# Two transformer layers on one core: first-batch weights in two parts, and the expert tiles' rows looked up in three tables from the last attention batches on

## The diff under test

1. **Start.** The Q/K/V weights come in two transfers of 256 KB; ACT and DVE handle each part by itself. POOL clears `qs` and `ks` behind the first `rstd`. Batch 0's rotation is done by DVE (`rope_0`). The `_lo` parts of the output and shared weights move from DVE to POOL. Batch 0's maxima use three banks, and step 0 has an order of its own, `STEP_0`, in which `front` of batch 1 comes at the end.
2. **End of phase A.** Steps 8 to 10 are replaced by the string `DRAIN`: A is `attend` of batch 7; t, w: T and W of batch 6; s, u: S of batches 5 and 6; T, W, S: those of batch 7; X, Y, Z: three tables; G: the gathers of the first three tiles; M: a slot of the tile pipeline. Table X takes the 17 full tiles that batches 0 to 5 fill for certain, Y the next 4 (batches 0 to 6), Z the remaining 18. 14 of the 44 tile slots stand in `DRAIN`, 8 of them ahead of Z.
3. **Queues.** SP loads 17 token-number lists behind X, 4 behind Y, and from tile 12's store on 8 at once and then one per store. POOL's gathers stand in the tile slots, three tiles ahead. ACT issues three of the weight transfers at the end of batch 7's `attend`, the others in `prep`.
4. **Prep.** The `wb_lo` splits go from DVE to POOL, the rows where tokens find results are worked out from three tables (five products on POOL, nine small operations on DVE). The tile pipeline's up products write bank pair P and its down products bank pair C (they were the other way round), since C is still in use.

```diff
+def full_tiles(batches):
+
+    return -(-(batches * S * TOPK - EXPERTS * (P - 1)) // P)
+
+
+TABLE_FROM = (0, full_tiles(6), full_tiles(7), NTILE)
...
+IDS_AT, AHEAD = 12, 3
+DRAIN = "AsAtAtAsAtsAssAsAwAsAwXAwAuAuAuAu" + "GTuTuTuYWMWMMWMSMSMSSMSMSZSMMMMMM"
...
+FREE_BANKS = (0, 1, 2, 0, 1, 2, 0, 1, 2, 0, 1, 2, 0, 1, 2, 0)
...
+STEP_0 = "QQQQQQQFFFFQFQLFLFLF"
...
+            *streams, table, ready, tiles = streams
...
-            for step in range(-1, BATCHES + 3):
+            last = BATCHES - 1
+            for step in range(-1, BATCHES):
                 live = {c: stream[c](step - lag) for c, lag in LAGS.items() if 0 <= step - lag < BATCHES}
-                for c in PATTERN_A:
+                for c in STEP_0 if step == 0 else PATTERN_A:
                     if c in live:
                         next(live[c])
+            drain = {"A": stream["A"](last), "t": stream["T"](last - 1), "T": stream["T"](last), "w": stream["W"](last - 1), "W": stream["W"](last),
+                     "s": stream["S"](last - 2), "u": stream["S"](last - 1), "S": stream["S"](last),
+                     "X": table(0), "Y": table(1), "Z": table(2), "G": ready(), "M": tiles}
+            for c in DRAIN:
+                next(drain[c])
...
-            sp.dma_start(wa_raw[:, 0:O_UP], w_a[:, 0:O_UP]).then_inc(c_in["qkvo"], 16)
+            for k in range(KD):
+                c = slice(k * 512, (k + 1) * 512)
+                sp.dma_start(wa_raw[:, c], w_a[:, c]).then_inc(qkv_in[k], 16)
...
+            late = h_d[(BATCHES - 2) * S:, :].rearrange("(p n) d -> p (n d)", p=P)
+            sp.dma_start(late, pT[0][:, :]).then_inc(id_zero, 16)
...
+            def table_ids(k, a, z):
+                sp.wait_ge(m_tab, k + 1)
+                for i in range(2):
+                    sp.wait_ge(scat[i], 16 * TOPK * NT * len(range(i, BATCHES - 2 + k, 2)))
+                for i in range(a, z):
+                    load_ids(i)
...
+            mid_out(BATCHES - 3)
+            rows_out(BATCHES - 2)
+            table_ids(0, *TABLE_FROM[0:2])
+            mid_out(BATCHES - 2)
+            rows_out(BATCHES - 1)
+            table_ids(1, *TABLE_FROM[1:3])
...
+                if i == 9:
+                    mid_out(BATCHES - 1)
+                if i == IDS_AT:
+                    table_ids(2, TABLE_FROM[2], TABLE_FROM[2] + 8)
+                if i >= IDS_AT and TABLE_FROM[2] + 8 + i - IDS_AT < NTILE:
+                    load_ids(TABLE_FROM[2] + 8 + i - IDS_AT)
+                rows_back(i)
...
+                if b == 0:
+                    for i, c in enumerate((slice(O_WO, O_UP), slice(O_UP, W_A))):
+                        pool.wait_ge(wa_hi_r, KD + i + 1)
+                        ops.tensor_tensor(wa_lo[:, c], wa_raw[:, c], wa_hi[:, c].bitcast(F32), ALU.subtract).then_inc(wa_rest_lo, 1)
...
+            def fetch(i):
+                k = next(k for k in range(3) if i < TABLE_FROM[k + 1])
+                if i in TABLE_FROM:
+                    pool.wait_ge(h_out, 16 * (BATCHES - 2 + k))
                 if i >= 4:
                     pool.wait_ge(m_ps, i - 3)
                 pool.wait_ge(ix_in[i % 4], 16 * (i // 4 + 1))
                 ops.indirect_dma_start(xt[i % 4][:, :], None, h_d[:, :],
                                        bass.IndirectOffsetOnAxis(ap=tb_x[:, i:i + 1], axis=0)).then_inc(m_in[i % 4], 16)
+
+            def ready():
+                pool.wait_ge(a_qkv, at(BATCHES, NT, 0))
+                for i in range(AHEAD):
+                    fetch(i)
+                yield
+
+            def tiles():
+                for s in range(M_SLOTS):
+                    if s + AHEAD < NTILE:
+                        fetch(s + AHEAD)
+                    yield
...
+                pool.wait_ge(m_tab, 4)
+                for i in range(5):
...
+                if b == BATCHES - 1:
+                    act.dma_start(wb_raw[:, :], w_b).then_inc(c_in["b1"], 16)
+                    act.dma_start(t12[:, :], tern12).then_inc(c_in["b2"], 16)
+                    act.dma_start(cs1[:, :], rope1).then_inc(c_in["b4"], 16)
...
-            def weights(i, a, z):
-                split(wa_raw[:, a:z], wa_hi[:, a:z], wa_lo[:, a:z], wa_hi_r, i, wa_lo_r)
+            def weights(k):
+                c = slice(k * 512, (k + 1) * 512)
+                split(wa_raw[:, c], wa_hi[:, c], wa_lo[:, c], wa_hi_r, k + 1, wa_lo_r)
...
+            def rope_0(t):
+                dve.wait_ge(a_raw, t + 1)
+                t1, t2 = (u[:, :].rearrange("p (h e j) -> p h e j", e=2, j=8) for u in (rt1, rt2))
+                cos = cosr[:, 0, t].rearrange("p h (o j) -> p h o j", o=1).broadcast_to([P, 24, 2, 8])
+                sin = cosr[:, 1, t]
+                src = raw[t][:, :].rearrange("p (h e j) -> p h e j", e=2, j=8)
+                ops.tensor_tensor(t1, src, cos, ALU.mult)
+                ops.tensor_tensor(t2[..., 0, :], src[..., 1, :], sin, ALU.mult)
+                link(ops.tensor_tensor(t2[..., 1, :], src[..., 0, :], sin, ALU.mult))
+                ops.tensor_tensor(src[..., 0, :], t1[..., 0, :], t2[..., 0, :], ALU.subtract)
+                ops.tensor_tensor(src[..., 1, :], t1[..., 1, :], t2[..., 1, :], ALU.add).then_inc(a_rope, 1)
+                dve.wait_ge(a_rope, t + 1)
...
-                if b == 1:
-                    weights(2, O_WO, O_UP)
-                    weights(3, O_UP, W_A)
...
+            def table(k):
...
+                link(ops.scalar_tensor_tensor(out=cnt, in0=base[:, :], scalar=0.0 if k == 2 else float(P - 1), in1=base0,
+                                              op0=ALU.subtract, op1=ALU.subtract))
...
+                    if s in TABLE_FROM[0:3]:
+                        pe.wait_ge(m_tab, TABLE_FROM.index(s) + 1)
```

More of the change, by code:

```diff
@@ L557, in shared @@
                 yield
-            phase_a(front, project, first, attend, tail, output, shared)
-            pool.wait_ge(m_tab, 1)
-            pool.wait_ge(h_out, 16 * BATCHES)
-            for i in range(NTILE):
+            def table(k):
[4 more added lines that the diff above has]
+                    pool.wait_ge(h_out, 16 * (BATCHES - 2 + k))
                 if i >= 4:
@@ L569, in _, with prep @@
                                        bass.IndirectOffsetOnAxis(ap=tb_x[:, i:i + 1], axis=0)).then_inc(m_in[i % 4], 16)
+            def ready():
[7 more added lines that the diff above has]
+                        fetch(s + AHEAD)
+                    yield
+            def prep():
+                n = BATCHES * TOPK * NT
+                pool.wait_ge(m_tab, 4)
+                for i in range(5):
+                    ops.tensor_tensor(row_e[:, i * n * EXPERTS:(i + 1) * n * EXPERTS].rearrange("p (n e) -> p n e", e=EXPERTS),
+                                      r_eq[:, :].rearrange("p (n e) -> p n e", e=EXPERTS),
+                                      tb_v[:, i * EXPERTS:(i + 1) * EXPERTS].rearrange("p (o e) -> p o e", o=1).broadcast_to([P, n, EXPERTS]),
+                                      ALU.mult).then_inc(m_pick, 1)
+                    yield
+                for i in range(4):
+                    c = slice(i * 512, (i + 1) * 512)
+                    pool.wait_ge(q_hi, i + 1)
+                    ops.tensor_tensor(wb_lo[:, c], wb_raw[:, c], wb_hi[:, c].bitcast(F32), ALU.subtract).then_inc(q_lo, 1)
+                    yield
+            slots = tiles()
+            phase_a(front, project, first, attend, tail, output, shared, table, ready, slots)
+            phase_m(slots, prep)
             def gather(b):
@@ L656, in front @@
                 if b == 1:
[L657 to L659 removed]
+                    act.wait_ge(c_in["shared"], 64)
+                    for c in (slice(O_WO, O_UP), slice(O_UP, W_A)):
+                        ops.activation(wa_hi[:, c], wa_raw[:, c], ACT.Copy).then_inc(wa_hi_r, 1)
                 yield
@@ L782, in prep @@
                         yield
-            phase_m(tiles, prep)
+                act.wait_ge(c_in["b4"], 32)
+                ops.activation(br_h[:, :], br_f[:, 0:4 * D], ACT.Copy).then_inc(setup_r, 1)
+                ops.activation(sel_r[:, :], br_f[:, 4 * D:4 * D + P], ACT.Copy).then_inc(setup_r, 1)
+                yield
+            slots = tiles()
+            phase_a(front, project, first, attend, tail, output, shared, table, ready, slots)
+            phase_m(slots, prep)
             turns = itertools.count(1)
@@ L1290, in scores @@
                 a, g, h = u // 4, u // 2 % 2, u % 2
-                before = [i for i in range(u) if FIRST_BANKS[i] == FIRST_BANKS[u]]
+                banks = first_banks(b)
+                before = [i for i in range(u) if banks[i] == banks[u]]
                 if before:
                     pe.wait_ge(a_max, at(b, 16, before[-1] + 1))
-                elif FIRST_BANKS[u] < 2 and b >= 1:
+                elif banks[u] < 2 and b >= 1:
                     pe.wait_ge(a_exp, at(b, 16, 0))
@@ L1416, in shared, with table, ready @@
                 yield
```

(10 more changed lines are left out.)

301 lines of the change are left out of this document (166 added, 135 removed).

## The computation

```python
x = L0_attn_x                                    # (8, 256, 256), float32
x = x + _L0_attn_ref(_layernorm(x), W_Q, W_K, W_V, W_O)       # 16 heads, 8 KV heads, rotary, softmax
x = x + _L0_ffn_ref(_layernorm(x), gate_w, router_bias, W1, W3, W2, sw1, sw3, sw2)
x = x + _L1_attn_ref(_layernorm(x), W_in, b_in, W_out, b_out) # linear attention
x = x + _L1_ffn_ref(_layernorm(x), w1, w2, w3)                # ternary weights
...
    scores = jax.nn.sigmoid(logits)              # in _L0_ffn_ref: 2048 tokens, 8 experts
    _, idx = jax.lax.top_k(scores + router_bias[None, :], 2)
...
    y = jnp.einsum('eth,ehd->etd', jax.nn.silu(h1) * h3, W2)   # experts, hidden 176
    out = jnp.einsum('etd,te->td', y, gate_full) # only the two chosen experts count
    return out + shared                          # shared: a dense expert, hidden 352
```

## Where the time went without the edit

| what | value |
|---|---|
| median of 3 runs (lowest, highest) | 705.36 us (703.39, 705.97) |
| profiled execution: span from first to last instruction | 697.6 us |
| median less that span (what lies around the span) | 7.8 us |
| PE busy | 524.6 us, 75% |
| DVE busy | 414.6 us, 59% |
| ACT busy | 278.3 us, 40% |
| POOL busy | 272.7 us, 39% |
| mean granted clock of PE | 0.909 |

### Its profile

The page is one execution under the profiler, slowest core; times in us unless marked ns, Lnnn a source line. Parts: engine busy times, 40 slices in busy tenths (PEclk is TensorE's granted clock), DMA queues, the critical chain, the costliest instruction groups (busy, mean ns, idle before and its releaser), DMA issues.

```text
span 697.6 us, 10415 instructions
## 1 busy us (share of the span) xinstructions
PE 524.6 (75%) x3562; PEld 423.7 (61%) x3562; DVE 414.6 (59%) x1005; ACT 278.3 (40%) x586; POOL 272.7 (39%) x384
## 2 busy tenths in 40 slices
PE   3276878888888988887652579999067898988866
PEld 2153545656565756564542479899056787877766
DVE  2443556757675766564424367976156787876642
ACT  2404454555546463615200247555022334333322
POOL 3606160736364545403022433432477544533200
PEclk9656989999999999989976699999679999999998
DMA  7500000010101010101000374444611011100000
GB/s 293 232 0 17 2 16 16 27 37 17 47 1 48 1 47 2 46 1 47 15 16 16 119 262 106 107 111 104 205 38 54 9 38 46 47 15 16 1 16 30
DMA packets 31347, 39.56 MB, mean 57 GB/s; under 512 B 9632, under 2 KB 27552, under 8 KB 30400
## 3 DMA queue, kind: packets, MB, share of 16 engines
q1 hardware_dynamic: 26016, 25.31, 10.9%
q0 software_dynamic: 4432, 9.33, 5.3%
q10 hardware_dynamic: 848, 4.26, 1.6%
HBM read 27.25 MB, written 11.51 MB: 56 GB/s over the span
## 4 chain that ended last, share of the span: by engine, by line
PE 54%; DVE 20%; ACT 11%; DMA 6%; issue 4%; POOL 3%; ACTq 2%; SPq 0%; DVEq 0%; POOLq 0%
PE bank_c L1301 5%; PE bank_s L1201 4%; ACT pT L705 3%; DVE nmx L909 3%; PE bank_p L1201 3%; PE bank_s L1332 3%; PE bank_g L1205 3%; PE bank_c L1205 3%; PE bank_c L1283 3%; PE bank_g L1207 2%; PE bank_c L1206 2%; PE bank_g L1206 2%; PE bank_c L1207 2%; DMA tb_x<-row_ids 2%; PE bank_p L1569 2%
## 5 line engine op out<-in xcount | busy, mean ns | idle before, releaser
L705 ACT ACTIVATE pT<-bank_s 128x512 f32<-128x512 f32 x128 | 69.5, 595 | 39.7 <-PE bank_s L1332 39.3
L909 DVE TENSOR_REDUCE nmx<-bank_c 128x2 f32<-128x512 f32 x80 | 55.1, 689 | 40.6 <-PE bank_c L1301 36.3
L568 POOL DMA_INDIRECT xt<-h_rows,tb_x x39 | 38.0, 975 | 64.1 <-DMA tb_x<-row_ids 56.2
L1301 PE MATMUL bank_c<-kT,qT 64*128 64x256 f32 x160 | 42.6, 348 | 25.0 <-DVE nmx L909 20.2
L472 POOL TENSOR_TENSOR rt<-raw,rope_sb 128x384 f32<-128x384 f32 x16 | 16.1, 1004 | 115.0 <-ACT raw L644 101.9
L1301 PEld LDWEIGHTS bank_c<-kT,qT 64*128 64x128 f32 x160 | 25.4, 198 | 49.2 <-DVE nmx L909 37.9
L850 DVE TENSOR_TENSOR mh_lo<-bank_s,mh_hi 128x512 fp32r<-128x512 f32 (+1 forms) x42 | 27.3, 651 | 37.0 <-ACT mh_hi L634 36.8
L1332 PE MATMUL bank_s<-qT,kT 64*128 64x512 f32 x128 | 36.9, 514 | 10.1 <-ACT pT L705 6.0
L577 POOL DMA_INDIRECT yg<-y_rows,row x32 | 31.5, 983 | 22.0 <-DMA y_rows<-yt 13.4
L1580 PE MATMUL bank_c<-w3q,fT_hi 128*128 128x256 f32 x96 | 27.3, 316 | 13.2 <-DVE fT_lo L850 13.2
L1283 PE MATMUL bank_c<-pT,vv 128*32 128x256 f32 x512 | 35.1, 393 | 1.3 <-ACT pT L705 1.2
(11 more groups left out here) (278 smaller groups left out, 1763.7 us busy)
## 6 DMA issues: line engine op xcount, KB each, us to landing
y_rows<-yt SPq DMA_DIRECT2D x39, 128.0 KB, 2.3
we_raw<-in_w_e SPq DMA_DIRECT2D x4, 1216.0 KB, 13.8
xL<-in_x SPq DMA_DIRECT2D x8, 256.0 KB, 3.0
xW<-in_x SPq DMA_DIRECT2D x8, 256.0 KB, 2.8
h_rows<-hB SPq DMA_DIRECT2D x8, 256.0 KB
x_mid<-xW SPq DMA_DIRECT2D x8, 256.0 KB, 2.2
xB<-x_mid SPq DMA_DIRECT2D x8, 256.0 KB, 4.2
out_y<-xB SPq DMA_DIRECT2D x8, 256.0 KB, 2.1
```

The lines of the kernel that those rows point to most:

```text
L568: ops.indirect_dma_start(xt[i % 4][:, :], None, h_d[:, :], bass.IndirectOffsetOnAxis(ap=tb_x[:, i:i + 1], axis=0)).then_inc(m_in[i % 4], 16)
L705: ops.activation(probs(a, h, tc), bS[h], ACT.Exp).then_inc(a_exp, 1)
L909: ops.tensor_reduce(dst, first_bank(u).rearrange("p (st n) -> p st n", st=NT), AX.X, ALU.max, negate=True).then_inc(a_max, 1)
L1301: ins = nc.tensor.matmul(first_bank(u)[:, st * S:(st + 1) * S], qT[r, q0:q0 + P], kT[r, a * S:(a + 1) * S], start=True, stop=True)
```

## On the chip

The edit saved 3.6% of the run time.

| | before | changed |
|---|---|---|
| median of the timed runs | 704.38 us (703.02 to 705.97) | 680.06 us (676.42 to 682.11) |
| ratio, 95% interval | | 0.9639 [0.9607, 0.9671] |
| span of the profiled execution | 697.6 | 678.4 |

The change is 24.3 us faster by the medians. The forecast was 36.8 faster, at 668.6. The time lies inside the range, near its upper end, so a third of the expected gain is missing. The question is where it went.

What follows compares the result with a forecast made beforehand. The prediction took PE to bound the tiles and a chain the hole before them. Terms -6.6, -29.0 and -1.2 sum to -36.8: span 697.6 becomes 660.8, plus 7.8 around it gives 668.6 us; range 656 to 682.

Steps and rivals of the forecast that it cites:

- rival 1: Drain: its tile slots gain nothing, only table and transfers are saved; 678.6 us, chance 0.15.
- the start's -10: Start: the end of its estimate if ACT's weight copies come 3 us earlier than assumed.
- case 3: End of phase A: T of batch 7 is not late by table X, 6 us; 662.6 us, chance 0.13.
- What bounds the kernel: PE bounds the expert tiles; the hole from 355 to 392 us is a chain, not work; another hole is the start.
- Start, -6.6: Batch 1's first product starts at 42.3 instead of 48.89 us, held behind POOL's `wa_lo`; ends -10 and -3.
- the row on POOL beside DVE: Start: half 1's rotation on DVE, overlapping POOL's stacking, would lose about 1.0 us, making the start -5.6.
- End of phase A, -29.0: Drain: tile 8's up product starts at 384.9 instead of 413.90 us; ends -35 and -19.
- Rival 2: Drain: ACT's 2.7 MB of weights meet the first gathers, the chain ends 4 us later; 672.6 us, chance 0.2.
- Tiles 8 to 38, -1.2: Tiles: -2.5 for weight transfers no longer meeting them, +1.3 for SP's eight loads delaying stores; ends -4 and +6.
- Gather and phase B, 0: Behind the tiles: gather and phase B keep their order, so no change in time.
- 5: Drain: SP reaches the loads behind table X late, so tiles cannot start early; near 679 us, chance 0.02.
- 4: Tiles: pauses in each slot keep PE at half clock, up to 2.12 us more per slot; up to 743 us, chance 0.03.

Runs made afterwards that it cites:

- before_control: The kernel before, unchanged, profiled a second time (span 705.2) and timed against itself: 705.72 us, ratio 0.9992.
- slots_behind: The changed kernel with all 14 tile slots of the drain behind table Z and the last S: 697.24 us, ratio 0.9887.
- ids_asum: The changed kernel with one number load ahead of each store from tile 9, and DVE's two sums at `prep`'s eighth and ninth piece: 675.96 us, ratio 0.9570.
- prep_order: As ids_asum, with DVE's row numbers behind the quantisation and POOL's `wb_lo` ahead of its products: 676.84 us, ratio 0.9574.
- no_start: The changed kernel with the old start (part 1 of the change undone): 685.59 us, ratio 0.9719.
- combo: The changed kernel with single number loads, later sums and first weight transfers, `prep` three slots earlier and reordered, quantisation in 18 half pieces: 670.59 us, ratio 0.9494.

## Looking back

### Why the prediction was right, and where it was not

Sign and mechanism held: a hole that was a chain was filled. The number was 11.5 us too low. That the range held is luck in part: its upper end was made for rival 1, which did not come, and the time came near it for another reason, a stretch that broke its own bound. (The lower end does not follow either: the start's -10 with case 3 gives 659.2, not 656.) By its own steps:

- **What bounds the kernel**: right for the hole, which was a chain; work put into it ran at a higher clock (0.87 and 0.91). Too broad for the tiles: PE is their bound outside the nine slots of the quantisation, where DVE is (19.97 of 21 us busy).
- **Start, -6.6**: right. 41.98 against the predicted 42.3, held by POOL's `wa_lo` as said; timed, 5.5 and 8.1. The sub-step at the first score (23.4, measured 24.57) was late, without effect, since POOL holds batch 1's first product. Some 0.8 us of that is the row on POOL beside DVE: the last two operations of half 1's rotation, beside POOL's stacking, took 0.89 and 0.60 us, those of half 0 took 0.36 and 0.35. The prediction had 1.0.
- **End of phase A, -29.0**: right. In the profiled pair the lead at the up product of tile 8 is 30.3, of which 2.9 were there at batch 6's `hB` (321.71 against 324.57), so 27.4 came from this part (29.1 against `before_control`). One row was misread without effect on the sum: the gather that landed at 391.57 was the second tile's, and the first tile's transposes ran at 390.04. Of its steps, with the same 2.9 taken off the old axis: output projection of batch 7 at 346.6, measured 347.49; shared expert 358.6, measured 361.93; rank 375.5, measured 377.44; tile 8 at 382.0, measured 383.60. The 1 to 3 us between fit the weights' transfers: a number load took 8.65 us beside them, and the transposes of slots 1 and 3 waited for gathers (0.16 and 1.10), the sign that the prediction named. Rival 2 happened, at 2.2 to 3.3 us instead of 4 by the medians, beside the forecast and not in place of it.
- **Tiles 8 to 38, -1.2**: this is the step that failed. From the up product of tile 8 to the start of the last store it took 85.7 us (383.60 to 469.32), where before it took 76.5: +9.2, and +7.7 against `before_control` (417.08 to 495.12). The bound of +6 did not hold it either. Three things in it were wrong. "The weights' transfers no longer meet these slots: -2.5" was true of three transfers out of five; the other two (1.3 MB) are issued at 405.95 and 406.31, in the midst of them, and a number load beside them took 6.08 us. SP's eight loads were priced at 8.4; with the ninth and that slow one they took 11.85, and ACT waited 4.2 for a store instead of the 1.3 given. And `prep` was priced as work that changes engines. What counted was its order: it now starts at slot 17 instead of slot 3, and the sums that had stood eleven slots behind their transfer stand two slots behind it, on the engine that makes `mh_lo`. Put at nothing, besides: a small DVE operation beside a `wb_lo` of POOL (1.87 us), and the half clock behind a long wait (some 1.6 us).
- **Gather and phase B, 0**: within what executions differ (209.1 from the last store's start, against 207.2 and 210.1).
- **Rivals**: 1 falls (`slots_behind`), 2 came in part, 3 and 5 did not come, 4 only for moments (0.50 from 422 to 424, but 1.00 from 442 to 461).

The parts don't sum without a rest: 4.1 for loads and sums and 2.2 to 3.3 for the transfers leave 4 to 5 of the 11.5 us. (The 2.5 of the halves are not among them, since the kernel before had that loss too.) The first profile of before being quick accounts for none of it, since the medians were compared. Most of the rest lies in the tiles too, for the 28 slots of `ids_asum` still take 71.4 us: there PE waits 1.84 us for the `mh_lo` behind the row numbers, with its clock at 0.50 from 428 to 430, 0.99 for the gather behind the scatter (1.38 in the change), and 1.7 at three other places. What each of these is worth in time stays open: `prep_order` took the row numbers out of these slots and gained nothing. The 1.1 us that the start misses in `no_start` are a further candidate.

### What to carry to other kernels

When work is moved into a hole, look at what follows it: a helper stream (`prep`) that starts later comes closer to its own transfers, and its first wait lands in front of the busiest engine's supply. Before removing one of two waits at a place, ask which wait is under it; here the first paid nothing alone and both together gave 4 us (the second was not taken out alone). And a helper's piece should be no longer than the slack of the slot it stands in, so cut it to that (0.29 us too much in nine slots were some 2.5 us).

### What the runs showed of the hardware

One DVE operation of 32 columns took 1.87 us, where its neighbours of the same shape took 0.18 and 0.19. The timeline of DVE and POOL:

```profile
426.49 0.18 DVE L1228 TENSOR_TENSOR row_m<-row_m,row_s 128x32 f32<-128x32 f32 x1
426.71 1.87 DVE L1229 TENSOR_TENSOR row_l<-row_l,row_m 128x32 f32<-128x32 f32 x1
```

```profile
427.24 1.28 POOL L668 TENSOR_TENSOR wb_lo<-wb_raw,wb_hi 128x512 fp32r<-128x512 f32 x1
```

It ended 0.06 us behind POOL's `wb_lo`. So did an operation of 1.95 us in `ids_asum`, while in `prep_order`, with no `wb_lo` beside it, that operation took 0.19. The Trainium skill (SBUF — State Buffer, section Who interferes with whom) calls the pair of ports that DVE and POOL share an exclusive lock; the ends of the rows agree. Their starts are not explained: by the record, the DVE operations began 0.5 to 0.6 us ahead of the `wb_lo` that they waited for.

Small loads on SP's queue were slow beside large transfers of ACT's: 17 number loads took 28.04 us beside ACT's 2.7 MB and 17.98 without. The Trainium skill (DMA: Bandwidth & Descriptors, section Issuing engines are not separate DMA queues) says that transfers of all engines end on the same 16 DMA engines and interleave; the rows agree. The gather issued behind four scatters on POOL took 6.21 us, twice the 3.13 of the earlier trace rows.

A wait of 3.31 us, in which PE did nothing, left its clock at 0.50 from 422 to 424, in the midst of slots at 1.00; in `combo`, whose longest wait for `mh_lo` from 383 us on was 0.8, the clock was 1.00 from 392 to 452.
